# A graph-attention kernel whose start is rewritten: rows of s1 of later groups through DRAM, scaled rows of a group in three wide operations, engine orders shifted by a group

## The chip, the cores and the metric

The kernel runs on one core of a Trainium2 chip. The metric is the device time of one execution in microseconds (us), as the median of the runs. Engines: TensorE (PE; its weight loads are listed as PEld), VectorE (DVE), ScalarE (ACT), GpSimd (POOL), and SyncE (SP), which here only starts transfers.

## The reference

One graph-attention layer over N = 4096 nodes with 128 features, cut to what is computed:

```python
h = relu(layernorm(x))                      # x: 4096 x 128
Wh = h @ W                                  # W: 128 x 128
s1 = Wh @ a1; s2 = Wh @ a2                  # 4096 each
e = leaky_relu(s1[:, None] + s2[None, :], 0.2)
att = softmax(where(adj > 0, e, -9e15), axis=1)   # adj: 4096 x 4096 int32
out = x + elu(att @ Wh)
```

## The kernel before, in words

The exponential of leaky_relu(s1[i] + s2[j]) is a product of a factor of i and a factor of j, and there are two such products, one for a positive and one for a negative sum. So every row of out is a sum over its neighbours j with positive sum of rows exp(s2[j]) Wh[j] (sum A), and over those with negative sum of rows exp(0.2 s2[j]) Wh[j] (sum B), each then scaled by a factor of i. The rows of factors times Wh are split into a high and a low float16 part, `YA` and `YB` (129 columns and twice that with the low part; the 129th column is the denominator). Masks are bytes that are read as fp8: `V` holds the edges of half a tile (2048 target columns of `adj`), `BT` those with the sign of sum B; `V` xor `BT` is the mask of sum A.

Nodes come in 8 groups of 512 (G = 8), a group in 4 slots of 128 (B = 4; 32 slots in all, S). Target group w (512 rows of the output) needs 4 tiles of `adj`, each worked in two halves of 16 source slots; a half is r = 0 to 7. Per half DVE makes the edges (`code_edges`, L392), the B mask (`mask_b`, L400) and the A mask (`mask_a`, L404), and PE runs 16 matmuls of sum A (L903) and 16 of sum B (L907), 258 columns each. The signs are made by ACT (`signs`, L739): one ACTIVATE of 512 columns per source slot, 32 for a target group; they go to one of the two halves of `T_mem`. Its input `s1row` is s1 of all nodes as a row, the same in all partitions; PE makes it group by group (`spread_s1`, L898, into PSUM bank `PR`), and ACT (even groups, `store_row`, L744) or DVE (odd groups, L471) copies it to SBUF before `PR` is used again.

The start, the ramp, goes over the source groups g = 0 to 7. Per group: row statistics (DVE L380 to L385, POOL L340 for the power -0.5), normalising (L280, two slots on DVE and two on POOL), transposes (PE L875), relu into `hT` (ACT L734), projection to Wh, s1 and s2 (PE L885), copies out (DVE L453, L455), the two factors (ACT L749, L750), `YA` high (ACT L757, 4 instructions) and low (DVE L420, 4), the product of B (POOL L351), `YB` high (ACT L762) and low (POOL L359), and 4 signs of target group 0. While that goes on, PE already sums the source slots of the first two tiles of target group 0 (`ramp_sums`, 16 matmuls per source group, two groups behind), with masks from `ramp_masks` (DVE L411, L413). After group 7 the remaining halves r = 4 to 7 of target group 0 follow (RAMP = 4), then target groups 1 to 7 in the steady loop. `half_summed` counts finished halves on PE; `sums_read` counts tiles whose PSUM sums DVE has read (`add_sums`, L515) after ACT has scaled the B sum (`scale_sums`, L790). PE starts a tile only when the tile two before it has been read.

Between r = 4 and the loop a flag is computed (`choose_path`, L494 to L506) from the extremes of s2, which PE transposes (L939) and spreads (L942); all engines load it and enter the loop, or a general path that these inputs do not take. The order on each engine is the order of the code; there is no scheduler.

Of the kernel before, what the change touches and what calls it, by code (L numbers as in the profile page):

```python
# [3 lines left out]


def build(nc, x, adj, adjT, W, a1, a2, out):
# [6 lines left out]
    N, D = x.shape  # L13
# [11 lines left out]
    R = 4  # L25

# [32 lines left out]
    with ctx:  # L59
# [17 lines left out]

        partB = WhM[:, 0:B * 2 * C].rearrange("p (s c) -> p s c", s=B)
# [3 lines left out]
        YA = sb("YA", [P, S, 2 * C], f16)  # L82
        YB = sb("YB", [P, S, 2 * C], f16)
# [185 lines left out]
        def h_count(w):  # L269

            d = sum(DVE_NORM[:w + 1])
            return d, (w + 1) * B - d

        def normalise(engine, w, first, last, ready):
            engine.wait_ge(rstd_ready, w + 1)
            if w >= 2:
                engine.wait_ge(h_transposed, w - 1)
            for b in range(first, last):
                s = w * B + b
                engine.tensor_scalar(h_sb[:, w % 2, b, :], x_sb[:, s, :], mv[:, s, 0:1], rstd[:, s:s + 1],  # L280
                                     ALU.subtract, ALU.mult).then_inc(ready, 1)

# [3 lines left out]
        def _(sp):  # L286
# [6 lines left out]
            for t in range(TILES):  # L293
                sp.dma_start(adj_sb[:, t, :], adjT[0, t]).then_inc(adj_loaded[t], 16)
# [33 lines left out]
        def _(pool):  # L328
            pool.memset(ones[:, :], 1.0).then_inc(consts_set, 1)
            pool.memset(minushalf[:, :], -0.5).then_inc(consts_set, 1)  # L330
            pool.memset(Wh[:, :, D:C], DEN_SCALE).then_inc(consts_set, 1)
            pool.memset(meanS[:, D:C], DEN_SCALE).then_inc(consts_set, 1)
            pool.memset(ident[:, :], 0.0).then_inc(consts_set, 1)
            pool.wait_ge(consts_set, 5)
# [8 lines left out]
            for w in range(3):  # L343
                invert_std(w)
            for g in range(G):

                pool.wait_ge(wh_stored, g + 1)
                pool.wait_ge(f2_ready, g + 1)
                if g >= 2:
                    pool.wait_ge(yb_ready, g - 1)  # L350
                pool.tensor_tensor(prodB[:, g % 2], Wh[:, slots(g), :], per_slot(F2[:, slots(g)], C),  # L351
                                   ALU.mult).then_inc(prodB_ready, 1)
                if g + 2 < G and DVE_NORM[g + 2] < B:
                    normalise(pool, g + 2, DVE_NORM[g + 2], B, h_pool_ready)
                if g + 3 < G:
                    invert_std(g + 3)
# [703 lines left out]
```

## Time and profile before

| | |
|---|---|
| time, median of 3 runs | 299.26 us (299.17 to 299.77) |
| the profiled execution | 298.53 us, its span 296.8 us |
| mean granted TensorE clock | 0.954 |
| PE busy | 261.1 us, 88% |
| DVE busy | 254.6 us, 86% |
| ACT busy | 204.2 us, 69% |
| POOL busy | 48.2 us, 16% |
| HBM read | 69.27 MB, 240 GB/s over the span |

The span runs from the first to the last instruction; the time lies 1.7 us above it. PE is busy without a gap from the end of the ramp to shortly before the end, and has its idle time in the ramp. A busy PE is not a PE at full clock: the granted clock stands beside the busy time where stretches are listed.

### The profile page before, as it was taken

How to read it: one execution, taken by the hardware profiler on the slowest of the kernel's cores; microseconds unless marked ns; L12 is line 12 of the kernel's file. 1: busy time of each engine (PE TensorE's matmuls, PEld its weight loads, DVE VectorE, ACT ScalarE, POOL GpSimd, SP SyncE). 2: the span in 40 equal slices, each digit the busy share in tenths (PEclk: the TensorE clock that was granted, in tenths of full speed). 3: DMA queues.
4: the chain of work that ended last, by engine and by line, in shares of the span. 5: the costliest groups of instructions: out<-in, count | busy, mean ns of one | idle time of the engine just before them, and what ended most of it. 6: DMA issues, size and time to landing. Idle time of an engine off the chain costs nothing.

```text
span 296.8 us, 6429 instructions
## 1 busy us (share of the span) xinstructions
PE 261.1 (88%) x2171; PEld 220.2 (74%) x2171; DVE 254.6 (86%) x533; ACT 204.2 (69%) x380; POOL 48.2 (16%) x53
## 2 busy tenths in 40 slices
PE   2854595766799999999999999999999999999991
PEld 1532374535588888888888888888888888888881
DVE  4899998757876999799979988998899799979983
ACT  3194787996989998877877777788778877301110
POOL 2296766640000001000100010010001000100000
PEclk9996979969599999999999999999999999999997
DMA  6997671002587788978887988688778978600000
GB/s 235 439 430 320 214 277 77 1 2 45 239 288 280 285 304 331 340 261 342 322 325 256 353 316 329 261 325 320 283 285 309 327 272 303 272 0 2 38 18 23
DMA packets 7060, 71.58 MB, mean 241 GB/s; under 512 B 834, under 2 KB 1476, under 8 KB 2948
## 3 DMA queue, kind: packets, MB, share of 16 engines
q1 hardware_dynamic: 6336, 69.47, 62.6%
q0 software_dynamic: 560, 1.84, 1.7%
q8 instruction: 9, 0.15, 0.2%
q10 hardware_dynamic: 148, 0.07, 0.1%
q14 instruction: 7, 0.06, 0.1%
HBM read 69.27 MB, written 2.10 MB: 240 GB/s over the span
## 4 chain that ended last, share of the span: by engine, by line
PE 76%; ACT 7%; POOL 6%; issue 5%; DVE 4%; DMA 1%; POOLq 0%; DVEq 0%; ACTq 0%
PE PA L903 37%; PE PB L907 37%; ACT T_mem L739 5%; POOL scratch L351 2%; POOL rstd L340 1%; POOL YB L359 1%; DVE scratch L280 1%; POOL scratch L280 1%; PE PR L898 1%; DVE V L392 1%; ACT YB L762 1%; DMA x_sb<-in_x 1%; PE PJ L885 1%; PE TP L875 1%; DVE stats L380 1%
## 5 line engine op out<-in xcount | busy, mean ns | idle before, releaser
L903 PE MATMUL PA<-YA,V 128*128 128x258 f16 x1024 | 231.3, 278 | 4.0 <-DVE WhM L515 4.0
L907 PE MATMUL PB<-YB,BT 128*128 128x258 f16 x1024 | 230.8, 277 | 0.0
L739 ACT ACTIVATE T_mem<-s1row,s (+1 forms) x256 | 160.2, 708 | 0.9 <-DVE BT L400 0.6
L903 PEld LDWEIGHTS PA<-YA,V 128*128 128x128 fp8e4 x1024 | 100.9, 98 | 20.2 <-issue 4.6
L907 PEld LDWEIGHTS PB<-YB,BT 128*128 128x128 fp8e4 x1024 | 101.4, 99 | 15.7 <-issue 0.7
L392 DVE TENSOR_SCALAR V<-adj_sb 128x2048 uint8<-128x2048 int32 x64 | 78.3, 1224 | 12.4 <-PE PB L907 12.4
L790 ACT ACTIVATE WhM<-PB,E 128x258 f32<-128x258 f32 x32 | 15.1, 472 | 45.2 <-PE PB L907 45.0
L400 DVE TENSOR_TENSOR BT<-V,T_mem 128x512 int32<-128x512 int32 x60 | 41.0, 683 | 4.8 <-ACT T_mem L739 4.3
L368 POOL DMA_DIRECT2D out<-scratch x7 | 8.4, 1202 | 205.3 <-DVE scratch L549 205.3
L404 DVE TENSOR_TENSOR V<-V,BT 128x512 int32<-128x512 int32 x60 | 41.0, 684 | 0.0
L898 PE MATMUL PR<-T_mem,warep 128*128 128x512 f32 x16 | 11.4, 803 | 15.9 <-ACT s1row L744 11.3
L515 DVE SCALAR_TENSOR_TENSOR WhM<-PA,E,WhM 128x258 f32<-128x258 f32 x32 | 15.3, 479 | 4.6 <-ACT WhM L790 3.1
L898 PEld LDWEIGHTS PR<-T_mem,warep 128*128 128x128 f32 x16 | 3.1, 238 | 16.9 <-ACT s1row L744 12.0
L734 ACT ACTIVATE T_mem<-TP 128x512 f32<-128x512 f32 x8 | 4.8, 594 | 14.5 <-PE TP L875 14.3
L280 DVE TENSOR_SCALAR scratch<-x_sb,mv,rstd 128x128 f32<-128x128 f32 x20 | 10.4, 568 | 2.4 <-POOL rstd L340 2.3
L420 DVE SCALAR_TENSOR_TENSOR YA<-WhM,F,YA 128x129 f16<-128x129 f32 x32 | 11.4, 414 | 1.1 <-ACT YA L757 1.1
L799 ACT ACTIVATE scratch<-scratch 128x128 f32<-128x128 f32 x4 | 1.2, 311 | 15.7 <-DVE scratch L571 15.7
L280 POOL TENSOR_SCALAR scratch<-x_sb,mv,rstd 128x128 f32<-128x128 f32 x12 | 11.9, 993 | 0.0
L351 POOL TENSOR_TENSOR scratch<-WhM,F 128x516 f32<-128x516 f32 x8 | 9.0, 1126 | 14.1 <-issue 12.6
L875 PEld LDWEIGHTS TP<-ident,scratch 128*128 128x128 f32 x32 | 4.5, 164 | 8.7 <-issue 8.3
L885 PE MATMUL PJ<-Wext,T_mem 128*128 128x130 f32 x64 | 9.5, 297 | 1.6 <-ACT T_mem L734 1.6
L340 POOL TENSOR_TENSOR rstd<-veps,minushalf 128x4 f32<-128x4 f32 x8 | 9.3, 1164 | 8.9 <-DVE veps L385 8.9
(85 smaller groups left out, 141.8 us busy)
## 6 DMA issues: line engine op xcount, KB each, us to landing
adj_sb<-in_adjT SPq DMA_DIRECT2D x32, 2048.0 KB, 7.7
x_sb<-in_x SPq DMA_DIRECT2D x8, 256.0 KB, 5.1
out<-scratch POOLq DMA_DIRECT2D x7, 256.0 KB, 3.3
out<-scratch SPq DMA_DIRECT2D x4, 64.0 KB, 1.9
BT<-in_W ACTq DMA_DIRECT2D x1, 64.0 KB, 3.3
BT<-in_a ACTq DMA_DIRECT2D x2, 0.5 KB
```

The lines of the kernel that those rows point to most:

```text
L280: engine.tensor_scalar(h_sb[:, w % 2, b, :], x_sb[:, s, :], mv[:, s, 0:1], rstd[:, s:s + 1], ALU.subtract, ALU.mult).then_inc(ready, 1)
L351: pool.tensor_tensor(prodB[:, g % 2], Wh[:, slots(g), :], per_slot(F2[:, slots(g)], C), ALU.mult).then_inc(prodB_ready, 1)
L392: dve.tensor_scalar(V[:, r % R, :], adj_sb[:, b, hf * HC:(hf + 1) * HC], 0.0, float(EDGE), ALU.is_gt, ALU.mult).then_inc(v_ready, 1)
L400: dve.tensor_tensor(half_words(BT, r), half_words(V, r), signs, ALU.bitwise_and).then_inc(bt_ready, 1)
L404: dve.tensor_tensor(half_words(V, r), half_words(V, r), half_words(BT, r), ALU.bitwise_xor).then_inc(at_ready, 1)
L515: dve.scalar_tensor_tensor(both[:, b, :], PA[b % 2][:, 0:2 * C], E[:, 0, bass.ds(w * B + b, 1)], partB[:, b, :], ALU.mult, ALU.add).then_i ...
L739: act.activation(T8[:, (w + 1) % 2, s, :], s1row[:, bass.ds(w * GC, GC)], ACT.Sign, bias=s12[:, s, 1:2]).then_inc(signs_ready, 1)
L790: act.activation(partB[:, b, :], PB[b % 2][:, 0:2 * C], ACT.Copy, scale=E[:, 1, bass.ds(w * B + b, 1)]).then_inc(partB_ready, 1)
L885: t = nc.tensor.matmul(projected[:, b // H, b % H, :], hT[:, w * B + b, :], Wext[:, :], start=True, stop=True)
L898: nc.tensor.matmul(PR[:, :], warep[:, 0, :], columns(w * GC, (w + 1) * GC), start=True, stop=True).then_inc(row_done, 1)
L903: return nc.tensor.matmul(PA[b % 2][:, 0:2 * C], fp8_slot(V, r, s % HS), YA[:, s, :], start=s == 0, stop=s == S - 1)
L907: return nc.tensor.matmul(PB[b % 2][:, 0:2 * C], fp8_slot(BT, r, s % HS), YB[:, s, :], start=s == 0, stop=s == S - 1)
```

## The change

Line numbers of the changed kernel are its own. Parts:

1. Scaled rows. The PSUM of a projection is laid out as four slots; DVE multiplies it straight from PSUM with both factors in one operation of 128 x 8 x 128 (`scale_rows`, L465) into a ring `prod` of three groups, whose 129th column is written by ACT's two factor operations; ACT makes all high parts in one operation of 128 x 8 x 129 (`high`, L815), POOL all low parts in one (L367). `YA` and `YB` become one tile `Y`. The copies of Wh (L455), ACT L757, DVE L420, POOL L351, ACT L762 and POOL L359 go.
2. Rows of s1. Only groups 0 and 1 are spread by PE (ROWS = 2). s1 of the other six groups is transposed in one matmul (L993) with the extremes of s2 (L994), copied to SBUF (`s1T`, 24 x 128), written to DRAM by POOL's queue and read back from there to all 128 partitions (L374, L379). The extremes of s2 and the spread that feeds the flag move: the spread now stands behind half r = 6 on PE.
3. Normalising. Groups 0 to 2 on DVE (4 slots each), groups 3 to 7 on POOL in two operations of 128 x 512 each (L353, L357), with a ring of four groups.
4. Orders. DVE does statistics five groups ahead; it reads s1, s2 and scales the rows of group g+1 in iteration g; halves r = 4 and 5 are coded and masked before the reads of sums. ACT makes the factors of group g+1 before the signs of group g, and scales the first two B sums before it begins the signs of target group 1. Ten of the 32 signs of target group 1 are made by POOL (L386), the other 22 by ACT.
5. The first two tiles of `adj` are loaded in two halves each.

```diff
+    HR = 4
-    DVE_NORM = [B if w < 2 else B - 2 for w in range(G)]
+    FIRST_POOL = 3
+    RING = 3
+    ROWS = 2
+    POOL_SIGNS = 10
...
+            for w in range(FIRST_POOL):
+                invert_std(w)
+            for w in range(FIRST_POOL, HR):
+                invert_std(w)
+                normalise(w)
             for g in range(G):
-                pool.tensor_tensor(prodB[:, g % 2], Wh[:, slots(g), :], per_slot(F2[:, slots(g)], C),
-                                   ALU.mult).then_inc(prodB_ready, 1)
...
+                pool.wait_ge(high_ready, g + 1)
+                pool.tensor_tensor(y_half(g, 1), prod[:, g % RING], y_half(g, 0), ALU.subtract).then_inc(y_ready, 1)
+                if g + HR < G:
+                    invert_std(g + HR)
+                    normalise(g + HR)
+            pool.wait_ge(s1T_ready, 1)
+            pool.dma_start(s1_dram[:, :], s1T[:, :]).then_inc(s1_written, 16)
...
+            pool.wait_ge(s1_written, 16)
+            pool.dma_start(s1row[:, ROWS * GC:N],
+                           s1_dram.rearrange("s p -> (s p)").partition_broadcast(P)).then_inc(rows_loaded, 16)
...
+            for k in range(POOL_SIGNS):
+                pool.tensor_scalar(T8[:, 0, S - POOL_SIGNS + k, :], s1row[:, GC:2 * GC], minus_s2[:, k:k + 1],
+                                   float(EDGE), ALU.is_lt, ALU.mult).then_inc(pool_signs, 1)
...
+            def scale_rows(g):
+                dve.wait_ge(f2_ready, g + 1)
+                out = prod[:, g % RING]
+                dve.tensor_tensor(out[:, :, :, 0:D], projected[:, :, 0:D].unsqueeze(2).to_broadcast([P, B, 2, D]),
+                                  out[:, :, :, D:C].to_broadcast([P, B, 2, D]), ALU.mult).then_inc(prod_ready, 1)
...
+            def high(g):
+                act.wait_ge(prod_ready, g + 1)
+                act.activation(y_half(g, 0), prod[:, g % RING], ACT.Copy).then_inc(high_ready, 1)
...
             for g in range(G):
                 if g + 1 < G:
                     store_hT(g + 1)
-                factors(g)
-                high_a(g)
+                high(g)
+                if g + 1 < G:
+                    factors(g + 1)
...
             act.wait_ge(e_ready, 1)
+            for b in range(RT):
+                scale_sums(0, b, True)
...
+            signs(1, 0, S // 2)
+            scale_sums(0, RT, True)
+            signs(1, S // 2, S - POOL_SIGNS - 1)
+            act.wait_ge(pool_signs, POOL_SIGNS)
+            signs(1, S - POOL_SIGNS - 1, S - POOL_SIGNS, POOL_SIGNS + 1)
+            act.wait_ge(rows_loaded, 16)
...
-                    spread_s1(g + 1)
+                    if g + 1 < ROWS:
+                        spread_s1(g + 1)
...
-                    if first and r == RAMP:
+                    if first and r == RAMP + 2:
+                        pe.wait_ge(s1T_ready, 1)
+                        pe.wait_ge(mm_step, 4)
+                        nc.tensor.matmul(PR[:, 0:2], ones[0:2, :], mmD[:, :], start=True, stop=True).then_inc(mm_spread, 1)
                         pe.wait_ge(hsum_step, 2)
                         pe.wait_ge(mmB_ready, 1)
```

One ramp iteration on ACT (T_mem,hsum<-TP is relu, T_mem<-s1row,s the signs, YA<-WhM and YB<-scratch the high parts). Before, group 2, with the copy of a row of s1 at its end:

```order
L734 ACTIVATE T_mem,hsum<-TP 128x512
L749 ACTIVATE F<-s,shift 128x4
L750 ACTIVATE F<-s,shift 128x4
L757 ACTIVATE YA<-WhM,F 128x129 x4
L762 ACTIVATE YB<-scratch 128x4x129
L739 ACTIVATE T_mem<-s1row,s 128x512 x4
L744 ACTIVATE s1row<-PR 128x512
```

Now, every group (WhM<-s,shift are the factors of the next group, Y<-WhM the high parts of this one):

```order
L796 ACTIVATE T_mem,hsum<-TP 128x512
L815 ACTIVATE Y<-WhM 128x8x129
L810 ACTIVATE WhM<-s,shift 128x4 x2
L801 ACTIVATE T_mem<-s1row,s 128x512 x4
L796 ACTIVATE T_mem,hsum<-TP 128x512
```

The copy is gone from the iteration, five operations have become one, and the factors of the next group now stand ahead of the signs of this one.

DVE at the end of the ramp, before (V<-adj_sb codes edges; BT<-V,T_mem 128x2x128 and V<-V,BT 128x2x128 are the masks of a ramp group, those of 128x512 the masks of a half; WhM<-PA,E,WhM reads the sums of a tile):

```order
L411 TENSOR_TENSOR BT<-V,T_mem 128x2x128
L413 TENSOR_TENSOR V<-V,BT 128x2x128
L392 TENSOR_SCALAR V<-adj_sb 128x2048
L478 TENSOR_REDUCE mm<-s 128x1
...
L624 TENSOR_REDUCE mmT<-PR 2x1
L626 TENSOR_SCALAR mmD<-ident,mmT 2x2
L400 TENSOR_TENSOR BT<-V,T_mem 128x512
L392 TENSOR_SCALAR V<-adj_sb 128x2048
L404 TENSOR_TENSOR V<-V,BT 128x512
L515 SCALAR_TENSOR_TENSOR WhM<-PA,E,WhM 128x258
```

Now, from the small operations on s1 and s2 on:

```order
L537 TENSOR_SCALAR u<-u 128x32
L433 TENSOR_SCALAR V<-adj_sb 128x2048
L441 TENSOR_TENSOR BT<-V,T_mem 128x512
L445 TENSOR_TENSOR V<-V,BT 128x512
L542 COPY s1T<-PR 24x128
L543 TENSOR_REDUCE mmT<-PR 2x1
L452 TENSOR_TENSOR BT<-V,T_mem 128x2x128
L454 TENSOR_TENSOR V<-V,BT 128x2x128
L546 TENSOR_SCALAR mmD<-ident,mmT 2x2
L441 TENSOR_TENSOR BT<-V,T_mem 128x512
L445 TENSOR_TENSOR V<-V,BT 128x512
L573 SCALAR_TENSOR_TENSOR WhM<-PA,E,WhM 128x258 x2
```

The masks of half r = 4 now stand ahead of those of the last ramp group, and the masks of r = 5 ahead of the first read of sums.

DVE between target group 0 and the loop, before (from the last masks of r = 7):

```order
L404 TENSOR_TENSOR V<-V,BT 128x512
L630 COPY meanS<-PR 128x128
L634 TENSOR_LOAD flag
L634 ISA x2
L635 COMPARE_AND_BRANCH
```

Now:

```order
L445 TENSOR_TENSOR V<-V,BT 128x512
L690 TENSOR_SCALAR hsumrep<-ones,hsum 128x128
L552 COPY mmB<-PR 128x2
L554 TENSOR_SCALAR ok<-mmB,shift 128x1
L555 TENSOR_SCALAR ok<-mmB,shift 128x1
L558 TENSOR_TENSOR ok<-ok 128x1
L561 SCALAR_TENSOR_TENSOR ok<-exp_lim,ok 128x1
L564 SCALAR_TENSOR_TENSOR flag<-exp_lim,ok 128x1
L433 TENSOR_SCALAR V<-adj_sb 128x2048
L695 COPY meanS<-PR 128x128
L699 TENSOR_LOAD flag
```

The flag's operations, which stood behind the first read of sums, now stand behind the masks of r = 7, and the edges of half 0 of target group 1 are coded behind them.

## Rows read from the trace of the kernel before

**Rows 1.** Windows: length, busy PE, PEld, DVE, ACT, POOL, granted clock, DMA share, GB/s

```profile
75.80:81.70 5.90, 5.87 (x28) 4.16 (x29) 5.76 (x12) 5.90 (x12) 0.00 (x0) 0.50 0.49 211
81.70:290.60 208.90, 208.85 (x1896) 183.40 (x1894) 186.26 (x324) 145.14 (x246) 8.41 (x7) 1.00 0.71 261
```

**Rows 2.** Waits of PE: who waited for whom, us in total, times, longest

```profile
PE PR L898 <- ACT s1row L744: 11.3, 4, 3.8
PE PR L898 <- DVE s1row L471: 4.7, 1, 4.7
PE PA L903 <- DVE WhM L515: 4.0, 1, 4.0
```

**Rows 3.** Timeline of ACT (start, us, instruction): signs of group 0, group 3, group 6

```profile
16.92 2.56 ACT L739 ACTIVATE T_mem<-s1row,s 128x512 int8<-128x512 f32 x4
...
37.87 0.60 ACT L734 ACTIVATE T_mem<-TP 128x512 f32<-128x512 f32 x1 [1.80 <-PE TP L875]
...
38.83 1.27 ACT L757 ACTIVATE YA<-WhM,F 128x129 f16<-128x129 f32 x4
40.15 0.64 ACT L762 ACTIVATE YB<-scratch 128x516 f16<-128x516 f32 x1
40.70 2.54 ACT L739 ACTIVATE T_mem<-s1row,s 128x512 int8<-128x512 f32 x4
...
58.88 2.54 ACT L739 ACTIVATE T_mem<-s1row,s 128x512 int8<-128x512 f32 x4
```

**Rows 4.** Timeline of PE, the projection of one group

```profile
40.95 1.06 PE L885 MATMUL PJ<-Wext,T_mem 128*128 128x130 f32 x8
```

**Rows 5.** Timeline of DVE in the ramp

```profile
10.41 1.12 DVE L280 TENSOR_SCALAR scratch<-x_sb,mv,rstd 128x128 f32<-128x128 f32 x4 [1.13 <-POOL rstd L340]
...
39.14 1.27 DVE L411 TENSOR_TENSOR BT<-V,T_mem 128x256 int32<-128x256 int32 x1
40.44 0.56 DVE L413 TENSOR_TENSOR V<-V,BT 128x256 int32<-128x256 int32 x1
...
42.65 0.67 DVE L455 COPY WhM<-PJ 128x512 f32<-128x512 f32 x1
...
44.37 0.86 DVE L380 BATCH_NORM_STATS2 stats<-x_sb 128x6 f32<-128x128 f32 x4
...
45.66 0.42 DVE L411 TENSOR_TENSOR BT<-V,T_mem 128x256 int32<-128x256 int32 x1
```

**Rows 6.** Timeline of POOL in the ramp

```profile
19.30 1.02 POOL L340 TENSOR_TENSOR rstd<-veps,minushalf 128x4 f32<-128x4 f32 x1
...
22.43 1.56 POOL L280 TENSOR_SCALAR scratch<-x_sb,mv,rstd 128x128 f32<-128x128 f32 x2
...
39.06 1.06 POOL L351 TENSOR_TENSOR scratch<-WhM,F 128x516 f32<-128x516 f32 x1 [2.57 <-issue]
```

**Rows 7.** Timeline of ACT and DVE from the ramp's end to the flag

```profile
69.84 5.01 ACT L739 ACTIVATE T_mem<-s1row,s 128x512 int8<-128x512 f32 x8
74.76 0.45 ACT L790 ACTIVATE WhM<-PB,E 128x258 f32<-128x258 f32 x1
75.25 0.48 DVE L515 SCALAR_TENSOR_TENSOR WhM<-PA,E,WhM 128x258 f32<-128x258 f32 x1 [2.63 <-ACT WhM L790]
75.65 0.15 DVE L494 COPY mmB<-PR 128x2 f32<-128x2 f32 x1
...
76.67 0.69 DVE L400 TENSOR_TENSOR BT<-V,T_mem 128x512 int32<-128x512 int32 x1
```

**Rows 8.** Timeline of DVE at the entry of the loop

```profile
84.25 0.28 DVE L630 COPY meanS<-PR 128x128 f32<-128x128 f32 x1
86.04 0.69 DVE L400 TENSOR_TENSOR BT<-V,T_mem 128x512 int32<-128x512 int32 x1 [1.50 <-ACT T_mem L739]
...
87.78 0.68 DVE L404 TENSOR_TENSOR V<-V,BT 128x512 int32<-128x512 int32 x1
```

**Rows 9.** DMA issues: tile, queue, count, size, median us to landing

```profile
out<-scratch POOLq DMA_DIRECT2D x7, 256.0 KB, 3.3
```

More of the change, by code:

```diff
@@ L159, in build @@
         a_loaded = sem("a_loaded")
+        adj_first = [sem(f"adj_first{i}") for i in range(RT)]
         adj_loaded = [sem(f"adj_loaded{i}") for i in range(TILES)]
@@ L267, in fp8_slot @@
             return m[:, r % R, j * P:(j + 1) * P].bitcast(fp8)
[L269 to L281, printed above, removed]
         block = ctx.enter_context(nc.Block())
@@ new lines, in _ @@
+            dve.tensor_scalar(shift[:, 2:3], shift[:, 0:1], ALPHA, LOG_SCALE, ALU.mult, ALU.add).then_inc(shift_ready, 1)
+            read_s12(0)
+            row_moments(2)
+            scale_rows(0)
+            row_stats(2)
+            normalise(2)
+            for w in range(3, HR + 1):
+                row_moments(w)
+                row_stats(w)
+            for a, extreme in enumerate((ALU.min, ALU.max)):
+                dve.tensor_reduce(exp_lim[:, a:a + 1], expo.bitcast(f32), AX.X, extreme).then_inc(lim_ready, 1)
@@ L581, in finish_end, with step @@
                                          ALU.add).then_inc(last_res_ready, 1)
-            def step(w, r, first, last):
+            def step(w, r, last):
                 mask_b(w, r)
@@ L607, in step @@
                         finish_end(1)
-                elif not first:
+                else:
                     if r == 5:
@@ L614, in step, with group @@
                         finish(w - 1)
-            def group(w, first, last):
-                for r in range(RAMP if first else 0, GH):
-                    step(w, r, first, last)
-                    if first and r == RAMP:
-                        choose_path()
+            def group(w, last):
+                for r in range(GH):
+                    step(w, r, last)
             dve.sem_inc(sums_read, 1)
-            dve.wait_ge(mm_transposed, 1)
-            dve.tensor_reduce(mmT[:, :], PR[0:2, 0:P], AX.X, ALU.max).then_inc(mm_step, 1)
-            dve.wait_ge(mm_step, 3)
-            dve.tensor_scalar(mmD[:, :], ident[0:2, 0:2], mmT[:, :], None, ALU.mult).then_inc(mm_step, 1)
             dve.wait_ge(e_ready, 1)
-            group(0, True, False)
+            add_sums(0, 0)
+            add_sums(0, 1)
+            code_edges(0, RAMP + 2, False)
+            mask_b(0, RAMP + 2)
+            mask_a(0, RAMP + 2)
+            dve.wait_ge(hT_ready, G)
+            dve.tensor_reduce(hsum1[:, :], hsum[:, :], AX.X, ALU.add).then_inc(hsum_step, 1)
+            code_edges(0, RAMP + 3, False)
+            mask_b(0, RAMP + 3)
+            mask_a(0, RAMP + 3)
+            dve.wait_ge(hsum_step, 1)
+            dve.tensor_scalar(hsumrep[:, :], ones[:, :], hsum1[:, :], 1.0 / N, ALU.mult,
+                              ALU.mult).then_inc(hsum_step, 1)
+            choose_path()
+            code_edges(1, 0, False)
             dve.wait_ge(mean_done, 1)
```

315 lines of the change are left out of this document (155 added, 160 removed).

## The prediction

> **What bounds the kernel now.** I read the windows first. From 75.8 us to 290.6 us PE has no idle time: 5.9 us at the lower of its two clock levels (granted 0.50, so 1.2 GHz), then 208.9 us at full clock [rows 1]. At full clock a sum matmul takes 208.90 / 1896 = 0.110 us; at the low level 5.90 / 28 = 0.211 us. The change leaves the 1920 matmuls of this stretch as they are, and the ending behind them too. So its time is decided by when half r = 4 of target group 0 starts on PE (75.8 us now; call it T), by the clock there, and by new gaps behind T.
>
> The waits of PE say what keeps T late: 16.0 us in five waits of `spread_s1` for the copies of the previous row of s1, and 4.0 us at the ramp's end for the first read of sums [rows 2]. The first sort lies in the ramp, where PE waits for what ACT and DVE must do anyway, so it can't be booked as a gain: the period of a ramp group has to be worked out anew. I do this by following each engine's order through the ramp with durations of before, and then the tail from the last ramp group to T.
>
> **Part 1, the ramp up to the signs of group 6.** In before they end at 58.88 + 2.44 = 61.3 us (four signs take 2.44 from start to the next start) [rows 3].
>
> New durations. `scale_rows`, 1024 columns from PSUM: 512 take 0.67 and 256 take 0.42 [rows 5], 1 ns a column, so 1.17. `high`, 1032 columns: 516 take 0.64, 129 take 0.32 [rows 3], so 1.07. POOL's low part doubles a 516-column operation of 1.06 [rows 6]: 2.2. POOL per group, while it still normalises: power 1.0, two operations of 1.05, low part 2.2, together 5.3.
>
> ACT's period, when nobody else is late: relu to projection start 0.75, projection 1.06 [rows 4], the read on DVE and two hand-overs 0.3 (`high` hides beside these), factors 0.37 (relu and factors together take 38.83 - 37.87 = 0.96 [rows 3]), signs 2.44: 4.9 us.
>
> DVE is late at first. It ends normalising group 1 at 11.5 [rows 5]; then come shift and s1, s2 of group 0 (to 12.3), half of group 2's statistics, `scale_rows` of group 0 (14.3), the rest of the statistics, POOL's power 1.0 [rows 6], normalising group 2 (17.0), statistics of two groups at 44.37 to 45.66 = 1.29 each [rows 5] (19.6), 0.4 of small reductions and half 0's edges (21.4, with a short wait for POOL), half of group 5's statistics, and only then s1, s2 of group 1: 22.3. ACT makes the factors of group 1 ahead of the signs of group 0, so these wait too: 22.8 to 25.2. In before they ended at 16.92 + 2.56 = 19.5 [rows 3], so the ramp starts nearly 6 us behind.
>
> In the next three groups DVE does masks, statistics, edges and wide scaling, and it shares something with POOL: the ramp's mask pair takes 1.27 + 0.56 = 1.83 while POOL works, against 0.84 when it doesn't (first mask 0.42) [rows 5, 6]. POOL is nearly always busy there now, so I charge the 1.83. Group 1: edges to 25.8, masks 27.6, statistics 28.4, copy of the row of s1 29.0, read 29.1, signs end 32.0. Group 2: scaling 1.17, statistics 0.5, edges 1.4, masks 1.83, statistics 0.8, read: signs end 38.2. Group 3 the same without the second statistics: 43.6. From there ACT's period holds: groups 4, 5, 6 end at 48.5, 53.4, 58.3. So the ramp gains only about 3 us. Bounds: without any stretch by POOL 56.5, with every DVE operation of these groups stretched 62.
>
> A rule speaks here. The Trainium skill, SBUF — State Buffer, "Who interferes with whom", says that a VectorE instruction with at most one SBUF input, outside its two-port modes, does not contend with GpSimd. By that rule `scale_rows` (PSUM and one SBUF input) is spared, as charged above; the slow mask pair has two SBUF inputs. Were it stretched like the masks, it would be about 1 us in three groups, T + 3. No row of before shows such an operation.
>
> **Part 2, the tail, from the signs of group 6 (S) to T.** In before it takes 75.8 - 61.3 = 14.5 us, since ACT does 8 signs of the next target group (5.0 us) before it scales the first B sum at 74.76, and DVE reads at 75.25 [rows 7]. Now ACT scales at once. But DVE's order has become the limit: masks of group 6 (S+0.9), small operations 0.6, edges of r = 5 1.13, masks of r = 4 0.6 + 0.68, s1T and mmT 0.45, masks of group 7 0.9: S+5.4, with POOL's low part of group 7 beside it S+6. Then PE's last 16 ramp matmuls: 1.8 or 3.4 us by the clock; eight of them must be done before ACT (0.45) and DVE (0.48) take the first tile: T = S+8.1 to S+9.5. I take S+8.9 = 67.2. **Gain 8.6**; bounds by those of S: 11.7 and 4.3.
>
> **Part 3, the clock behind T.** Before, the 4.0 us wait [rows 2] is followed by 28 matmuls at half clock, which cost 28 x 0.101 = 2.8 us. The wait now is under 1 us, though shorter idle stretches stand ahead of it. Bounds 0 and 2.8; I take the middle, **gain 1.5**.
>
> **Part 4, the flag behind r = 6.** PE now spreads the extremes there and waits for DVE's copy before the next matmul: small matmul, copy 0.15 [rows 7], two hand-overs, small matmul: **loss 0.6**. What hid it before was PE's wait ahead of T. More follows. Let X be PE's end of r = 6. The copy starts at X+0.45; it and the flag chain take 76.67 - 75.65 = 1.0 [rows 7]; edges of half 0 of target group 1 1.13; copy of the mean 0.3; from the end of this copy to the first mask in the loop 86.04 - 84.53 = 1.5 (the row names ACT, but ACT's signs were long there: it is the flag's load and the branch) [rows 8]; B mask, edges, A mask 88.46 - 86.04 = 2.4 [rows 8]; read of sums 0.48, on which the tile's buffer depends. Sum X+7.3. PE ends r = 7 at X + 1.05 + 3.5 = X+4.6 and waits: **loss 2.7**. In before the chain ran under r = 5 to 7. Bounds 2 and 4; if the wait lowers the clock, up to 2.8 more.
>
> **Part 5, POOL's ten signs and the trip through DRAM.** s1T is there at S+4.7; issue, write (a 256 KB store of this queue lands in 3.3 [rows 9]; this one is 12 KB) and second issue end at about S+9; the signs need no landing of the second. They are wanted by DVE's second mask in the loop at X+7.3, with X = T + 3 x 3.5 = S+19.4, so at S+26.7, and ACT adds one sign of 0.6 behind them: each may take 1.7. Price of one: between 0.78 (half of the pair of 128 columns) and four times that, 3.1 [rows 6]; the 512-column neighbour with two tensors takes 1.06. I take 1.4 and book **0.3** for stretches by DVE. Bounds 0 and +14. The Trainium skill, GPSIMD Engine Reference, "Elementwise — side-by-side cycle accounting", gives 769 ns for a tight loop over 512 elements; by it ten cost 7.7 us and nobody waits.
>
> The 1.5 MB read back into `s1row` and the halved first tiles cost nothing: the rows are first used in the loop, some 15 us after the issue, and DMA is at 0.71 of its time there [rows 1]. Fewer row spreads and copies are inside part 1.
>
> **Sum.** -8.6 - 1.5 + 0.6 + 2.7 + 0.3 = -6.5 us on the profiled execution's 298.53 (its span 296.8): 292.0. The median of the runs is 0.7 above that execution, so I predict 292.7 us.
>
> **Rivals.**
> - *The ramp is freer than I charge* (chance 0.20). POOL stretches nothing, T = 64.1, clock full: -11.7 - 2.8 + 0.6 + 2.2 = -11.7: 287.5. For: in before DVE has more operations with two SBUF inputs in a group than now. Against: POOL is busier, and DVE's late start doesn't depend on it.
> - *The ramp keeps its length* (0.17). Every shared stretch is paid, T = 71.5, no clock gained: -4.3 + 0.6 + 2.9 = -0.8: 298.4. For: POOL's own period of 5.3 would, stretched, pass ACT's 4.9. Against: PE, ACT and DVE have 8 us of slack to POOL's normalising by my schedule.
> - *POOL's signs are late* (slower; 0.10). One mechanism: DVE's second mask in the loop waits for ACT's count, which waits for POOL. At 3.1 each they end at S+40 with ACT's sign, 14 us late: 299.3 - 6.5 + 14 = 306.8. From 1.7 each it costs, from about 2.3 it eats the gain. For: 0.78 for only 128 columns. Against: 1.06 for 516 columns in a heavier operation.
> - *The order does not act* (0.03): PE's start hangs on something not moved, say `adj` or x; 299. In before no PE wait names a transfer behind the first us.
>
> My forecast has 0.50; its own range is 289 to 296.
>
> **How the numbers follow.** Less than 0.2% (0.6 us) can't be told from no change here. Faster: 0.50 + 0.20 + 0.14 of the third case's 0.17 and late signs by less than the gain: 0.84. Same: 0.05. Slower: 0.11. The range leaves out the far end of each outer case: 286.5 to 299.3.
>
> **What would show it.** PE's first matmul of r = 4 at 67 (64 to 71.5) in the timeline, with full clock soon; signs of group 0 ending at about 25, those of group 6 at about 58; ACT's iterations 4.9 apart after group 3; mask pairs near 1.8 in groups 1 to 3. A wait of PE of about 2.7 us ahead of the loop's first matmul, named by DVE's read of sums; POOL's ten signs of 1.4 each, ending before DVE's second mask in the loop. I'm wrong if the ramp's groups are not 4.9 to 6.5 apart, if PE waits behind T for more than some 4 us in total, or if the steady loop changes its 0.110 a matmul.

## The result, and the profile after the change

The change makes the kernel slower. Median of four runs 308.68 us (308.38 to 311.14), against 299.51 us for the kernel before, measured with it: ratio 1.032, 95% interval 1.027 to 1.038. The forecast was 292.7 us, faster; the time lies beyond its range. It is close to that of the rival with POOL's late signs (306.8), which had one chance in ten, but that closeness is in part luck: the rival booked 14 us for the signs alone, and they cost about half of that; losses that it didn't have make up the rest. The profiled execution took 308.72 us, its span 307.0 us against 296.8.

In the page of the kernel after, PE is busy about as long as before (262.2 us against 261.1), so most of what was added to the span is idle time of PE:

```profile
PE 262.2 (85%) x2160; PEld 220.4 (72%) x2160; DVE 250.4 (82%) x492; ACT 190.6 (62%) x335; POOL 71.6 (23%) x55
```

The waits say where (who waited for whom, us in total, times, longest). The five waits for copies of s1 and the wait at the ramp's end [rows 2] are gone. In the ramp other waits have taken their place, for ACT's relu (17.5 us) and for DVE's A masks (7.2 us), so PE is idle there as much as before (30.9 us up to T, against 29.5). New behind the ramp are two waits of PE in the first halves of the loop and a chain behind the second: PE for DVE's A mask, DVE for ACT's count, ACT for POOL's signs, POOL for its write to DRAM.

```profile
PE PJ L938 <- ACT T_mem L796: 17.5, 7, 9.0
PE PA L956 <- DVE V L454: 7.2, 5, 2.5
PE PA L956 <- DVE WhM L573: 3.9, 1, 3.9
PE PA L956 <- DVE V L445: 3.7, 1, 3.7
ACT T_mem L801 <- POOL T_mem L386: 12.4, 1, 12.4
DVE BT L441 <- ACT T_mem L801: 7.6, 1, 7.6
POOL s1row L379 <- DMA s_rows<-s1T: 4.4, 1, 4.4
```

The timeline of PE (start, us, instruction, in brackets the idle time before it and who ended it) puts them in place. The 16 matmuls of the last ramp group start at 69.01, and half r = 4 follows them without a gap at 71.96: that is T, 75.8 before [rows 1].

```profile
69.01 0.27 PE L956 MATMUL PA<-Y,V 128*128 128x258 f16 x1 [2.49 <-DVE V L454]
...
83.97 0.46 PE L1024 MATMUL PR<-Wext,hsumrep 128*128 128x128 f32 x2 [0.34 <-DVE mmB L552]
...
91.89 0.38 PE L956 MATMUL PA<-Y,V 128*128 128x258 f16 x1 [3.88 <-DVE WhM L573]
...
101.70 0.37 PE L956 MATMUL PA<-Y,V 128*128 128x258 f16 x1 [3.73 <-DVE V L445]
```

POOL's timeline shows why the last wait is there. Ten signs take 23.33 us. They end at 98.2, and only then does ACT count its last one:

```profile
68.19 0.74 POOL L374 DMA_DIRECT2D s_rows<-s1T  x1 [3.43 <-DVE s1T L542]
68.97 0.74 POOL L377 TENSOR_SCALAR minus_s<-s 128x10 f32<-128x10 f32 x1
74.12 0.63 POOL L379 DMA_DIRECT2D s1row<-s_rows  x1 [4.41 <-DMA s_rows<-s1T]
74.84 23.33 POOL L386 TENSOR_SCALAR T_mem<-s1row,minus_s 128x512 int8<-128x512 f32 x10
```

Windows (length, busy PE, PEld, DVE, ACT, POOL, granted clock, DMA share, GB/s) show what each wait drags behind it: PE at 0.50, the lower level of 1.2 GHz, right behind both waits and at the end of the ramp, and full clock from 108 us on.

```profile
92.00:96.80 4.80, 4.80 (x24) 3.32 (x23) 0.00 (x0) 0.00 (x0) 4.61 (x3) 0.50 0.90 372
101.70:107.00 5.30, 5.29 (x25) 3.72 (x26) 4.07 (x6) 5.30 (x10) 0.00 (x0) 0.50 0.48 145
69.40:72.80 3.40, 3.40 (x18) 2.40 (x17) 1.45 (x4) 1.07 (x3) 0.31 (x1) 0.52 1.00 427
...
108.00:300.00 192.00, 192.00 (x1720) 167.12 (x1719) 173.46 (x304) 127.83 (x218) 7.94 (x7) 1.00 0.70 256
```

The last row hides a loss that no wait names: 192.00 / 1720 = 0.1116 us a matmul with PE never idle, against 208.90 / 1896 = 0.1102 before [rows 1]. The stores of POOL, one in every target group of 256 matmuls, give it sharply: after the change 208.47 - 179.85 = 28.62 us from one to the next, 0.1118 a matmul; before it (the second pair of lines) 227.50 - 199.32 = 28.18 us, 0.1101.

```profile
179.85 1.27 POOL L395 DMA_DIRECT2D out<-scratch  x1 [27.33 <-DVE scratch L607]
208.47 1.27 POOL L395 DMA_DIRECT2D out<-scratch  x1 [27.34 <-DVE scratch L607]
```

```profile
199.32 1.40 POOL L368 DMA_DIRECT2D out<-scratch  x1 [26.79 <-DVE scratch L549]
227.50 1.40 POOL L368 DMA_DIRECT2D out<-scratch  x1 [26.78 <-DVE scratch L549]
```

The account, from these rows: T -3.9; clock behind T -2.4 (4 matmuls at the lower level in place of 28); bubble of the flag +1.1; wait at the loop's entry +3.9, and 24 matmuls at half clock behind it 4.80 - 24 x 0.112 = +2.1; wait for POOL's signs +3.7, and 25 matmuls behind it +2.5; slower matmuls, an estimate for the 1800 or so at full clock, +0.0017 x 1800 = +3.0. Sum +10.0 of the 10.2 us by which the span grew.

### The profile page after: what moved, and what is told of

The parts are those of the page before. It is cut to its first block, busy times and chain, and to the rows that moved or that the text cites. A ratio compares the mean times of both kernels' runs of the same rounds, so it can differ in the third digit from the quotient of the medians.

```text
span 307.0 us, 6300 instructions
## 1 busy us (share of the span) xinstructions
PE 262.2 (85%) x2160; PEld 220.4 (72%) x2160; DVE 250.4 (82%) x492; ACT 190.6 (62%) x335; POOL 71.6 (23%) x55
## 4 chain that ended last, share of the span: by engine, by line
PE 66%; DVE 14%; POOL 8%; ACT 5%; issue 5%; DMA 1%; POOLq 0%; DVEq 0%; ACTq 0%
PE PB L960 33%; PE PA L956 32%; POOL T_mem L386 7%; ACT T_mem L801 3%; DVE stats L409 2%; DVE V L454 2%; DVE WhM L465 2%; DVE V L433 2%; DVE BT L452 1%; ACT WhM L810 1%; DVE scratch L422 1%; POOL rstd L347 1%; DVE veps L416 1%; DMA x_sb<-in_x 1%; PE PJ L938 1%
## 5 line engine op out<-in xcount | busy, mean ns | idle before, releaser
L956 PE MATMUL PA<-Y,V 128*128 128x258 f16 x1024 | 237.1, 280 | 14.8 <-DVE V L454 7.2
L960 PE MATMUL PB<-Y,BT 128*128 128x258 f16 x1024 | 236.9, 280 | 0.0
L956 PEld LDWEIGHTS PA<-Y,V 128*128 128x128 fp8e4 x1024 | 102.5, 100 | 33.5 <-issue 15.0
L960 PEld LDWEIGHTS PB<-Y,BT 128*128 128x128 fp8e4 x1024 | 101.6, 99 | 17.0
L433 DVE TENSOR_SCALAR V<-adj_sb 128x2048 uint8<-128x2048 int32 x64 | 78.9, 1233 | 14.2 <-PE PB L960 14.2
L938 PE MATMUL PJ<-Wext,T_mem 128*128 128x130 f32 x64 | 11.0, 324 | 17.5 <-ACT T_mem L796 17.5
L938 PEld LDWEIGHTS PJ<-Wext,T_mem 128*128 128x128 f32 x64 | 9.6, 226 | 19.9 <-ACT T_mem L796 19.7
L386 POOL TENSOR_SCALAR T_mem<-s1row,minus_s 128x512 int8<-128x512 f32 x10 | 22.5, 2252 | 0.9
L367 POOL TENSOR_TENSOR Y<-WhM,Y 128x1032 f16<-128x1032 f32 x8 | 18.1, 2266 | 10.9 <-ACT Y L815 10.9
L465 DVE TENSOR_TENSOR WhM<-PJ,WhM 128x1024 f32<-128x1024 f32 x8 | 9.8, 1222 | 3.9 <-ACT WhM L810 3.9
L409 DVE BATCH_NORM_STATS2 stats<-x_sb 128x6 f32<-128x128 f32 x32 | 6.9, 276 | 3.6 <-DMA x_sb<-in_x 3.6
L815 ACT ACTIVATE Y<-WhM 128x1032 f16<-128x1032 f32 x8 | 8.5, 1062 | 0.0
## 6 DMA issues: line engine op xcount, KB each, us to landing
adj_sb<-in_adjT SPq DMA_DIRECT2D x4, 1024.0 KB, 10.4
```

The source lines that it names most:

```text
L367: pool.tensor_tensor(y_half(g, 1), prod[:, g % RING], y_half(g, 0), ALU.subtract).then_inc(y_ready, 1)
L386: pool.tensor_scalar(T8[:, 0, S - POOL_SIGNS + k, :], s1row[:, GC:2 * GC], minus_s2[:, k:k + 1], float(EDGE), ALU.is_lt, ALU.mult).then_in ...
L433: dve.tensor_scalar(V[:, r % R, :], adj_sb[:, b, hf * HC:(hf + 1) * HC], 0.0, float(EDGE), ALU.is_gt, ALU.mult).then_inc(v_ready, 1)
L465: dve.tensor_tensor(out[:, :, :, 0:D], projected[:, :, 0:D].unsqueeze(2).to_broadcast([P, B, 2, D]), out[:, :, :, D:C].to_broadcast([P, B, ...
L938: t = nc.tensor.matmul(projected[:, b, :], hT[:, w * B + b, :], Wext[:, :], start=True, stop=True)
L956: return nc.tensor.matmul(PA[b % 2][:, 0:2 * C], fp8_slot(V, r, s % HS), Y[:, s, 0, :], start=s == 0, stop=s == S - 1)
```

## The experiments

Each time stands with its ratio to the kernel before, measured on the same chip; its median was 298.4 to 299.5 us on these occasions. The changed kernel wasn't measured again beside the experiments, so a difference to its 308.68 us is good to about 1 us.

**e1: POOL's signs back on ACT.**

```diff
-            for k in range(POOL_SIGNS):
...
-            signs(1, S // 2, S - POOL_SIGNS - 1)
...
-            act.wait_ge(pool_signs, POOL_SIGNS)
-            signs(1, S - POOL_SIGNS - 1, S - POOL_SIGNS, POOL_SIGNS + 1)
+            signs(1, S // 2, S)
```

> The changed kernel with all 32 signs of target group 1 made by ACT, none by POOL. Theory L (POOL's signs of 2.25 us each are late, and that wait of 3.7 us plus the half clock behind it is about 6.6 us): ACT ends its 32 signs at about 92.5 us instead of 99, DVE's second mask in the loop comes in time for PE, PE's second wait is gone: about 302 us. Rival R (the wait belongs to DVE's late entry into the loop and ACT is needed anyway): unchanged, 308 to 309 us.

301.31 us, ratio 1.011 (1.004 to 1.018). PE's second wait is nearly gone, and the first remains:

```profile
91.79 0.27 PE L949 MATMUL PA<-Y,V 128*128 128x258 f16 x1 [3.13 <-DVE WhM L569]
96.22 0.27 PE L949 MATMUL PA<-Y,V 128*128 128x258 f16 x1 [0.69 <-DVE V L441]
```

So the signs on POOL cost some 7.4 us of the 9.2 (7.1 if each kernel is set against the kernel before of its own measurement); but without them the change is still slower than before. Part of this isn't the second wait: the first wait is 3.13 us and no longer 3.88, and full clock follows it, where 24 matmuls ran at the lower level before.

**e2: five signs on POOL.** `POOL_SIGNS = 5`.

> The changed kernel with 5 of the 32 signs on POOL instead of 10. Theory L: POOL ends at 74.8 + 5 x 2.25 = 86, ACT at about 90, both before PE needs them; about 302 us as with ACT alone, the first wait of 3.9 us ahead of the loop stays. If the price of a sign falls with fewer of them or POOL's signs also slow DVE, it would lie below e1; rival R: 308 to 309 us.

303.47 us, 1.017 (1.011 to 1.022). The second wait is gone with five too. The time lies 2.2 above e1, but the intervals overlap, and what of that is the five signs wasn't separated. One sign took 2.48 us here in the mean:

```profile
75.14 12.42 POOL L386 TENSOR_SCALAR T_mem<-s1row,minus_s 128x512 int8<-128x512 f32 x5
```

**e3: the changed kernel with the rows of sum A and sum B in areas of their own. e4: the kernel before with `YA` and `YB` interleaved as in `Y`.**

```diff
-        Y = sb("Y", [P, S, 2, 2 * C], f16)
+        Y2 = sb("Y", [P, 2, S, 2 * C], f16)
+        Y = Y2[:, :, :, :].rearrange("p a s c -> p s a c")
```

> The changed kernel with the rows for sum A and those for sum B in two separate areas of the tile again, as before; nothing else. Theory Y (the alternation of the two in one row of the tile is what makes a target group in the loop 28.6 us instead of 28.2): 7.5 groups x 0.43 = 3.2 us less, 305.5 us, period 28.2. Rival (the period is longer for another reason, such as DVE's or the DMA's timing): 308.7 us, period 28.6.

> The kernel before with YA and YB as alternating rows of one tile; nothing else. Theory Y: period 28.6 us, 3.2 us more, 302.7 us. Rival: 299.5 us, period 28.2.

e3 305.85 us, 1.024 (1.019 to 1.028); e4 301.98 us, 1.012 (1.006 to 1.017). The window 130 to 200 us holds nothing but full clock and a PE that is never idle; here it is of e3, and under it of e4:

```profile
130.00:200.00 70.00, 70.00 (x638) 61.57 (x636) 64.34 (x110) 54.52 (x92) 2.54 (x2) 1.00 0.85 315
```

```profile
130.00:200.00 70.00, 70.00 (x629) 60.92 (x627) 63.54 (x106) 55.00 (x92) 2.79 (x2) 1.00 0.81 297
```

The kernel before has 638 matmuls in this window, the changed one 629:

```profile
130.00:200.00 70.00, 70.00 (x638) 61.56 (x637) 64.17 (x107) 54.88 (x93) 3.46 (x3) 1.00 0.83 306
```

```profile
130.00:200.00 70.00, 70.00 (x629) 60.93 (x627) 63.09 (x106) 54.58 (x92) 2.53 (x2) 1.00 0.83 301
```

So the layout carries the whole effect, and in both directions: 2.8 us gained by this edit, 2.8 us lost (against 299.2 of the kernel before, measured with it) by the opposite edit in a kernel otherwise untouched.

**e5: POOL makes its signs ahead of the read back from DRAM.** The ten `tensor_scalar` stand ahead of `pool.wait_ge(s1_written, 16)` and the `dma_start` behind it.

> The changed kernel with POOL's ten signs ahead of its wait for the write to DRAM and of the read back, nothing else. POOL waits 4.4 us there, so the signs begin at about 70 us and end at about 93 instead of 98. Theory L: DVE's second mask in the loop starts at about 94, PE's second wait is gone or under 1 us: 302 us. The rows of s1 then land only at about 101 us; if ACT's entry into the loop decides (rival T, the trip through DRAM), 307 to 309 us.

313.01 us, 1.046 (1.040 to 1.053): above both of the times expected, a miss that teaches more than a hit. POOL starts 5.1 us earlier and the second wait shrinks to 0.27. But the read back is now issued at 94.1 and lands 8.2 us later, at 102.3. ACT, which must have all rows of s1 before it enters the loop, starts its next signs at 103.59 and holds PE up a tile later:

```profile
69.74 24.27 POOL L383 TENSOR_SCALAR T_mem<-s1row,minus_s 128x512 int8<-128x512 f32 x10
94.07 0.63 POOL L386 DMA_DIRECT2D s1row<-s_rows  x1
```

```profile
109.74 0.37 PE L956 MATMUL PA<-Y,V 128*128 128x258 f16 x1 [8.46 <-DVE WhM L573]
```

The trip through DRAM isn't free in either order: ahead of the signs it delays them, behind them it delays the loop.

**e6: one arithmetic step in POOL's signs.** The multiplication by 8 is left out, so these signs have a wrong size.

```diff
-                                   float(EDGE), ALU.is_lt, ALU.mult)
+                                   None, ALU.is_lt)
```

> The changed kernel with POOL's signs by one arithmetic step instead of two (compare, without the multiply by 8; the bit that the mask of target group 1 looks for is then not set by POOL, which is the part left out). It prices the operation: theory C (a POOL operation of one input costs by its columns, about 0.29 + 512 x 0.0038 us, whatever the steps): still 2.2 us each, 308.7 us. Rival (it costs by steps): 1.2 us each, and then about 302 us.

304.48 us in two runs (302.62 and 306.35). The duration is what was asked for: 1.87 us each, from

```profile
79.13 18.70 POOL L386 TENSOR_SCALAR T_mem<-s1row,minus_s 128x512 int8<-128x512 f32 x10
```

against 2.33 in the kernel after (from one to the next, in the mean). Undisturbed ones, the median, take 1.56 and 1.995. So the second step is a fifth of the price; most belongs to the operation itself.

**e7: the flag earlier.** PE spreads the extremes behind r = 4, the mean behind r = 5, and DVE's flag operations stand ahead of the masks of r = 7.

> The changed kernel with the spread of the extremes behind half r = 4, the mean behind r = 5 and the flag's operations on DVE ahead of the masks of r = 7; signs as in the changed kernel. The 1.1 us around the flag's matmuls and PE's wait of 3.9 us ahead of the loop go, but PE then reaches the second half of target group 1 sooner and waits there for POOL's signs until the same 101.7 us: only the half clock behind the first wait can be gained, 306 to 308.5 us. If instead the two waits add up, as parts of separate chains, 302.

311.18 us, 1.037 (1.030 to 1.045): not the gain expected. The wait at the entry is gone as forecast, but all of it reappears in the next one:

```profile
105.44 0.37 PE L956 MATMUL PA<-Y,V 128*128 128x258 f16 x1 [10.25 <-DVE V L445]
```

3.88 + 3.73 = 7.6 of before this edit have become 10.25. The two waits stood in series ahead of one deadline, POOL's last sign, so whatever PE saves ahead of it, the first wait, the bubble of the flag and the half clock between, it spends waiting there. That the time isn't the same but 2.5 us longer comes from the ramp, which ran 3 us longer in this execution (the last 16 ramp matmuls start at 72.05 and not 69.01): a mask was held for 2.18 us in one group more than in the kernel after, and two more projections ran at half clock (rows of DVE, then of PE):

```profile
29.02 2.18 DVE L454 TENSOR_TENSOR V<-V,BT 128x256 int32<-128x256 int32 x1
43.65 2.18 DVE L454 TENSOR_TENSOR V<-V,BT 128x256 int32<-128x256 int32 x1
```

```profile
27.18 2.10 PE L938 MATMUL PJ<-Wext,T_mem 128*128 128x130 f32 x8 [9.29 <-ACT T_mem L796]
36.24 2.10 PE L938 MATMUL PJ<-Wext,T_mem 128*128 128x130 f32 x8 [1.29 <-ACT T_mem L796]
49.50 2.10 PE L938 MATMUL PJ<-Wext,T_mem 128*128 128x130 f32 x8 [0.76 <-ACT T_mem L796]
```

The second held mask overlaps POOL's low part (43.30 for 2.25 us in this trace); a shift of a microsecond decides whether the two meet. e6 and e8, whose ramp has the same code, show two held masks as well and are 3.0 and 2.4 us late at the signs of group 6; the kernel after had one such projection and one such mask. It is the likely reason why these kernels scatter by some 3 us from run to run; each has one trace only, so it isn't shown.

**e8: the three mends together.** Five signs on POOL, separate areas, flag early.

> The changed kernel with three mends together: 5 signs on POOL, the rows for the sums in separate areas, the flag early. If the losses are those named: 308.7 - 6.5 (signs) - 3 (rows) - 1.1 - 3.1 and some 2 of half clock (flag) = 293 us, ahead of the kernel before by what the earlier first half (72 against 75.8 us) and its clock bring. Rival (something else of the ramp or loop is lost too): 297 or more.

295.73 us, 0.988 (0.980 to 0.995), although its profiled execution had the longer ramp. Behind T only this wait of PE is left:

```profile
95.17 0.27 PE L957 MATMUL PA<-Y,V 128*128 128x258 f16 x1 [0.56 <-DVE V L446]
```

From e2 (303.5), less the 2.8 of the layout, the early flag takes 5.0 us here (the wait of 3.1 and the half clock behind it), where in e7 it took nothing.

**e9: the kernel before with one step of the change.** ACT scales the first B sum ahead of its 8 signs.

```diff
+                if first:
+                    scale_sums(w, 0, True)
                 next_signs(w, 0, first)
...
-                    scale_sums(w, b, first)
+                    if not (first and b == 0):
+                        scale_sums(w, b, first)
```

> The kernel before with one step of the change alone: ACT scales the first B sum ahead of the 8 signs that stood before it (the rest of its order stays). Theory (the tail of part 2 is right in its first step, and it could be had without the new ramp): in before DVE waits 2.63 us for that scaled sum, and PE 4.0 us for DVE; without it DVE reads at about 72.6, PE starts r = 4 at about 73.2 in place of 75.8 (-2.6), with a wait of about 1.4 us; if PE then stays at the upper clock, another -2.8. Expected 294 to 297 us against before's 299.4, 296 as one number. Rival (DVE's or ACT's order behind it takes the time back at the loop's entry, since ACT's signs come 0.5 us later and the same work stands in front of the loop): 299.

296.41 us, 0.992 (0.989 to 0.995), the time expected, though not by the theory alone. PE starts r = 4 at 72.75 and stays at full clock (the row has 0.27 us, one at half clock 0.38 to 0.42):

```profile
72.75 0.27 PE L906 MATMUL PA<-YA,V 128*128 128x258 f16 x1 [1.33 <-DVE WhM L515]
```

T came 3.1 us earlier and 2.8 of half clock went, together 5.9; 2.9 of it were handed back in two new waits ahead of the loop and in it, which is what the rival had said in kind:

```profile
81.60 0.27 PE L906 MATMUL PA<-YA,V 128*128 128x258 f16 x1 [1.42 <-issue]
...
93.86 0.27 PE L906 MATMUL PA<-YA,V 128*128 128x258 f16 x1 [1.48 <-DVE V L404]
```

So one moved step gives 2.7 us. Its T of 72.75 is only 0.8 later than that of the whole rewritten ramp (71.96).

**e10: an earlier read of group 1, in the changed kernel. e11: the same in the kernel with the three mends.** DVE copies s1, s2 of group 1 and scales its rows ahead of the statistics of groups 3 and 4.

```diff
             normalise(2)
-            for w in range(3, HR + 1):
+            read_s12(1)
+            row_moments(3)
+            scale_rows(1)
+            row_stats(3)
+            for w in range(4, HR + 1):
...
-                if g + 1 < G:
+                if g and g + 1 < G:
```

> The changed kernel, with DVE reading s1, s2 of group 1 and scaling its rows ahead of the statistics of groups 3 and 4, so that ACT's factors and signs of group 0 aren't held until 23.9 us. Theory D (DVE's late start costs ramp time): signs of group 0 end some 4 us earlier, those of group 6 by 1.5 to 3 us, 306.5 us. Theory E (groups 1 to 3 are bounded by the sum of DVE's work, which the order doesn't change): signs of group 6 end within 1 us of 61.5, time 308.7 as the changed kernel.

> The three mends together (5 of POOL's signs, the rows of the A and B sums in two separate areas, the flag chain ahead of the masks of r = 7) and the early read of group 1. By theory D 1.5 to 3 us below the kernel with the three mends (295.7): 293.5. By theory E the same as that, 295.7.

e10 307.69 us, 1.031 (1.026 to 1.035), which can't be told from the kernel after (1.027 to 1.038). Its profiled execution, the fastest of four, shows the theory's step all the same. ACT's signs of group 0 start at 17.6 instead of 23.9, those of group 6 at 55.96 instead of 59.09:

```profile
17.60 2.54 ACT L805 ACTIVATE T_mem<-s1row,s 128x512 int8<-128x512 f32 x4
...
55.96 2.54 ACT L805 ACTIVATE T_mem<-s1row,s 128x512 int8<-128x512 f32 x4
```

and part of it is handed back at POOL's signs, where PE's wait grows from 3.73 to 5.62. e11 293.47 us, 0.980 (0.978 to 0.983): the fastest kernel of this study. The step from e8, 2.3 us, is the size of theory D, but the two intervals overlap, so it is likely and not proved.

**e12: the 12 KB write issued by ACT's queue.** `act.wait_ge(s1T_ready, 1)` and the `dma_start` stand behind ACT's exponential; POOL keeps the read back and the signs.

> The changed kernel with the 12 KB write of s1T issued by ACT's queue behind ACT's exponential (ACT waits for PE there anyway, 5.03 us before its first scaled sum) in place of POOL's queue; the read back and the ten signs stay on POOL. In the changed kernel 5.9 us lie between the issue on POOL (68.2) and the issue of the read back (74.1), and POOL's signs start behind it. Theory Q (the queue of POOL makes the write slow): it lands in about 2 to 3 us, the signs start some 3 us earlier, PE's wait for the second half shrinks from 3.7 to about 1, with less half clock: 305 us. Theory M (a write of 24 rows to DRAM takes that long from any queue, or the read of s1T's landing is what costs): the same 5 to 6 us, 308.7.

308.48 us, 1.033 (1.032 to 1.035): nothing gained. The issue on ACT's queue comes at 68.08, and POOL may go on at 74.54, 6.5 us later; from POOL's own queue it was 5.9.

```profile
74.54 0.78 POOL L377 DMA_DIRECT2D s1row<-s_rows  x1 [9.32 <-DMA s_rows<-s1T]
```

POOL's queue isn't what makes the write slow. In both kernels two 2 MB loads of `adj` fill the DMA engines in these microseconds (DMA share 1.00 in the row 69.40:72.80 above, 0.94 in e12); that the small write stands behind them is plausible, and no run took them away.

## Why the prediction failed, step by step

**Part 5, POOL's signs: the term that decided.** Booked at 0.3. Two inputs missed. The price of one sign was taken as 1.4 us from the nearest row; it is 2.25 in the page's mean and 2.33 from one to the next. Seven of the ten lie near the shortest (the line gives shortest, median and longest in ns), so an undisturbed sign costs 2.0, and the stretches, for which the 0.3 was booked, make some 2.6 of the 23.3:

```profile
L386 POOL TENSOR_SCALAR T_mem<-s1row,minus_s x10: 1994/1995/3033, 74.8 to 96.2; 128x512 int8<-128x512 f32 x10
```

The bounds (0.78 and 3.1) held it, and the text had even worked out that about 2.3 each eats the gain. The choice between them was the fault: the neighbour of 1.06 for 516 columns is a tensor_tensor, and the one row of the right operation, 0.78 for 128 columns, pointed to the upper end. And the start came at S+13.3, not S+9 (S = 61.5): s1T was copied 6.3 us behind S in place of 4.7, and the write took 5.9 from issue to the next issue, priced from a row of 3.3 for a 256 KB store. The price is what decided: at 1.4 each, ten signs begun at S+13.3 and ACT's one behind them would have ended at about S+28, ahead of DVE, which was ready for them at 91.5, S+30; at 2.33 each and begun at S+9, at S+33, behind it. The loss: 3.7 of wait and 2.5 of half clock; e1 gives 7.4 for the whole. The Trainium skill, GPSIMD Engine Reference, "Elementwise — side-by-side cycle accounting", has 769 ns for a tight loop of 512 elements; the measured 2252 ns (1995 undisturbed) decides. The Trainium skill, DMA: Bandwidth & Descriptors, "Anatomy of one DMA — SWDGE (gpsimd) path", fits a transfer as 2.0 us plus its bytes over the rate; the 12 KB took 5.6 us to landing here, beside loads of 2 MB.

**Part 4, the flag.** The mechanism and place were right: PE waits for DVE's read of sums ahead of the loop. 2.7 was forecast, 3.9 came. X was 83.2, and the read ended at 91.5, X+8.3 against X+7.3: one flag operation took 0.47 instead of 0.16, the way from the copy of the mean to the first mask 1.85 instead of 1.5, the A mask 1.09 instead of 0.69 (beside POOL's signs). The half clock behind it, named as "up to 2.8 more", was left out of the sum and came at 2.1. The bubble was 1.1, not 0.6.

**Part 1, the ramp.** Signs of group 6 ended at 61.5, not 58.3, just inside the bound of 62. In before they ended at 61.3, so the rewritten ramp gained nothing, and all of the earlier T comes from the tail. From group 4 on the period of 4.9 was right (49.18, 54.14, 59.09 in ACT's timeline; from group 3 to 4 it was 5.4). The loss is older: group 0 ended 1.1 late, group 1 3.4 late (35.4 against 32.0), and the later groups stayed 2.2 to 3.2 late. The charge of 1.83 for a pair of masks was wrong in kind, not only in size: the pairs of the first four groups took 3.3, 0.8, 2.4 and 2.2 us. These operations of DVE aren't slowed beside POOL by a factor, they are held until POOL's instruction is done. In the timeline of DVE:

```profile
19.39 1.03 DVE L416 TENSOR_SCALAR veps<-mv 128x4 f32<-128x4 f32 x1
...
20.73 1.87 DVE L433 TENSOR_SCALAR V<-adj_sb 128x2048 uint8<-128x2048 int32 x1
...
28.88 2.18 DVE L454 TENSOR_TENSOR V<-V,BT 128x256 int32<-128x256 int32 x1
...
62.73 2.06 DVE L532 TENSOR_SCALAR u<-s,shift 128x32 f32<-128x32 f32 x1
```

and of POOL:

```profile
19.36 1.04 POOL L353 TENSOR_TENSOR scratch<-x_sb,mv 128x512 f32<-128x512 f32 x1
20.48 1.04 POOL L357 TENSOR_TENSOR scratch<-scratch,rstd 128x512 f32<-128x512 f32 x1
21.48 3.06 POOL L367 TENSOR_TENSOR Y<-WhM,Y 128x1032 f16<-128x1032 f32 x1
...
28.53 2.25 POOL L367 TENSOR_TENSOR Y<-WhM,Y 128x1032 f16<-128x1032 f32 x1
...
62.68 2.08 POOL L367 TENSOR_TENSOR Y<-WhM,Y 128x1032 f16<-128x1032 f32 x1 [2.31 <-ACT Y L815]
```

An operation on 4 columns (0.17 us elsewhere) and one on 32 (0.2) each begin within 0.05 us of one of POOL's and end with it, at 20.4 and 64.8. The edges at 20.73 lose 0.65 to POOL's operation that ends at 21.5, and then it is POOL's turn: its low part takes 3.06 where it takes 2.08 alone. `scale_rows`, spared by the rule as predicted, took 1.21 to 1.23 in all groups (1.17 forecast). The part of the rule that I had not used is the one that bit: the Trainium skill, SBUF — State Buffer, "Who interferes with whom", adds that tensor_scalar can enter a two-port mode, in which the first of the two engines keeps the ports for its whole instruction and the other waits; rows L416, L433 and L532 agree. The mask at 28.88, with two inputs in SBUF, was held too: it ends at 31.06, 0.28 behind POOL's operation.

**Part 2, the tail.** S+8.9 was forecast, S+10.4 came. The held operation of 32 columns (+1.9) stood on DVE's path to the last masks; most of the last 16 ramp matmuls ran at half clock, which the text had priced. Gain of T 3.9, under the lower bound of 4.3. (The upper bound of 11.7 doesn't follow from the parts: 56.5 and S+8.1 give a T of 64.6, a gain of 11.2. No step hung on it.) That the order is what counts in this part was right, and e9 shows it in the kernel before.

**Part 3, the clock behind T.** Forecast 1.5, measured 2.4, within the bounds.

**The missing term.** "The change leaves the 1920 matmuls of this stretch as they are" was wrong. They read their rows from another layout, and cost 0.0017 us more each: 3.0 us. The text named a changed cost of a matmul among what would make it wrong, but no rival had it, although the diff shows `YA` and `YB` becoming one tile.

So of the forecast's -10.1 of gain 6.3 came, and in place of losses of 3.6, 16.3. All three of the signs named for being wrong came: the signs of groups 0 and 1 start 9.1 us apart, PE waits 7.6 us behind T, and a matmul of the loop costs 0.1118.

## What to carry to other kernels

When work goes to an idle engine, take its price from the same operation, form and size, or set it near the upper bound and ask at which price the forecast turns; here that price had been worked out and then weighted at one in ten. Waits in series ahead of one deadline can't be mended singly: the early flag gained nothing alone and, by difference, 5 us once POOL's signs were no longer late. And before rewriting a ramp, follow the last wait ahead of the steady part: one moved line in the old kernel (e9) gave nearly the T of the whole rewrite and was faster, while the rewrite pays only with several mends together (three in e8, 1.2% under before; four in e11, 2.0%).

## What the runs showed of the hardware

- Where the moving rows of alternate matmuls lie changes their cost with no other sign in the profile: 0.1101 us with the rows of each sum in an area of their own, 0.1118 with the two sums' rows interleaved (28.18 and 28.62 us a target group). Why is open.
- POOL's tensor_scalar on f32: 0.32 us for 10 columns (e12; 0.74 right behind the issue of a transfer), 0.78 for 128 [rows 6], 1.995 for 512 with an int8 result and two steps (median; up to 3.03), 1.56 with one step (e6).
- Some operations of DVE (tensor_scalar, masks with both inputs in SBUF) that began beside one of POOL's tensor_tensor ended with it or 0.3 us behind it: up to 2.2 us for one of 0.2 to 0.4. Whether they meet differed between traces of kernels with the same code in the ramp.
- What a wait of PE costs beyond itself isn't fixed. The waits of 4.04 (before), 3.88 and 3.73 (after) were followed by 28, 24 and 25 matmuls at the lower clock level, 2.1 to 2.8 us. But behind 3.13 in e1 the clock stayed full (1.00), behind 3.61 in e3 13 matmuls were at the lower level, behind 10.25 in e7 13; behind 3.96 in e5 eleven started in 1.2 us at full clock (1.00) and then 16 at the lower level (0.50). Behind 1.33 in e9 it stayed full.
